# The stretch up to the first mixture-of-experts unit, rewoven, with constant matmuls and later weight splits

**Trace summary.** The page is one execution under the profiler, slowest core; times in us unless marked ns, Lnnn a source line. Parts: engine busy times, 40 slices in busy tenths (PEclk is TensorE's granted clock), DMA queues, the critical chain, the costliest instruction groups (busy, mean ns, idle before and its releaser), DMA issues.

```text
span 262.9 us, 4209 instructions
## 1 busy us (share of the span) xinstructions
PE 223.6 (85%) x1633; PEld 169.8 (65%) x1633; DVE 168.8 (64%) x341; ACT 141.9 (54%) x299; POOL 27.1 (10%) x25
## 2 busy tenths in 40 slices
PE   3987168996587888998899989889999989999995
PEld 3484111343432475686579968766998889989995
DVE  2549979677578519887882697969348788350112
ACT  4138800661167137348876655786786865665530
POOL 8300000000050000300000240000016200000000
PEclk9979755599655899999999999999999999999999
DMA  6900970000000900000000000000000000000000
GB/s 163 407 0 5 246 309 3 1 0 2 3 0 5 234 3 0 0 3 1 1 2 2 0 20 4 2 0 2 0 2 1 22 0 0 4 20 2 0 2 20
DMA packets 5297, 9.82 MB, mean 37 GB/s; under 512 B 598, under 2 KB 4254, under 8 KB 5022
## 3 DMA queue, kind: packets, MB, share of 16 engines
q1 hardware_dynamic: 5278, 9.56, 12.4%
HBM read 5.84 MB, written 0.52 MB: 24 GB/s over the span
## 4 chain that ended last, share of the span: by engine, by line
PE 46%; DVE 14%; ACT 9%; POOL 3%; issue 2%; DVEq 0%; ACTq 0%; POOLq 0%
PE PB L559 16%; PE PB L452 5%; PE PB L539 5%; DVE nmax L971 4%; PE PB L541 4%; PE PB L540 4%; ACT hT L819 3%; ACT pT L751 3%; POOL early L215 3%; PE PB L442 3%; PE PB L501 2%; PE PB L424 2%; DVE early L1016 1%; DVE early L1006 1%; PE PB L463 1%
## 5 line engine op out<-in xcount | busy, mean ns | idle before, releaser
L819 ACT ACTIVATE hT<-PB,early_in 128x256 f32<-128x256 f32 x128 | 51.0, 474 | 30.2 <-PE PB L541 29.9
L559 PE MATMUL PB<-w,hT 128*128 128x128 f32 x512 | 63.0, 276 | 0.0
L559 PEld LDWEIGHTS PB<-w,hT 128*128 128x128 f32 x512 | 60.2, 192 | 0.4
L971 DVE TENSOR_REDUCE nmax<-PB 128x1 f32<-128x512 f32 x64 | 40.6, 685 | 11.9 <-PE PB L424 11.2
L751 ACT ACTIVATE pT<-PB 128x512 f32<-128x512 f32 x64 | 35.1, 595 | 16.6 <-PE PB L442 16.2
L539 PE MATMUL PB<-x2h,w1h 128*128 128x256 f32 x128 | 40.8, 319 | 2.6 <-ACT hT L819 2.0
L424 PE MATMUL PB<-qkst 96*128 96x512 bf16 x64 | 27.2, 469 | 10.6 <-DMA qkst<-parts 6.7
L540 PE MATMUL PB<-x2l,w1h 128*128 128x256 f32 x128 | 35.7, 279 | 0.0
L541 PE MATMUL PB<-x2h,w1l 128*128 128x256 f32 x128 | 35.7, 279 | 0.0
L442 PE MATMUL PB<-qkst 99*128 99x256 bf16 x128 | 27.1, 330 | 7.7 <-ACT pT L751 7.5
L1104 DVE SCALAR_TENSOR_TENSOR xT<-PB,comb,xT 128x128 f32<-128x128 f32 x48 | 14.6, 346 | 29.4 <-PE PB L559 29.1
(11 more groups left out here) (137 smaller groups left out, 256.2 us busy)
## 6 DMA issues: line engine op xcount, KB each, us to landing
qkst<-parts SPq DMA_DIRECT2D x12, 256.0 KB, 4.6
hT<-in_w SPq DMA_DIRECT2D x1, 2048.0 KB, 10.2
w<-in_w SPq DMA_DIRECT2D x1, 2048.0 KB
late_in<-in_late SPq DMA_DIRECT2D x1, 718.0 KB, 6.2
xT<-in_xT SPq DMA_DIRECT2D x2, 256.0 KB, 4.1
out<-xT SPq DMA_DIRECT2D x4, 128.0 KB, 1.8
early_in<-in_early SPq DMA_DIRECT2D x1, 278.5 KB, 2.9
cond_in<-in_cond SPq DMA_DIRECT2D x1, 96.5 KB, 2.5
```

Of the source, the lines that this page charges most:

```text
L559: last = mm(PB[:, OUTB[e], t * P:(t + 1) * P], hT[:, k % RING, f, t * P:(t + 1) * P], w2[:, e, f, :], start=(f == 0), stop=(f == FT - 1))
L819: go(hT[:, k % RING, f, :], PB[:, HIDB + f // 2, (f % 2) * UT:(f % 2 + 1) * UT], ACT.Gelu_apprx_tanh, bias=early_in[:, EARLY["b1"]][:, e * ...
L971: v_.tensor_reduce(nmax[:, u, i, h:h + 1], PB[:, MAXB + n % 2, :], AX.X, ALU.max, negate=True).then_inc(s["smax_red"], 1)
```

**Old kernel.**

| | before |
|---|---|
| time, median of 3 runs | 262.75 us (262.71 to 265.31) |
| the profiled execution | 264.71 us |
| its span | 262.9 us, 4209 instructions |
| PE, DVE, ACT busy | 223.6 us (85%), 168.8 us (64%), 141.9 us (54%) |
| chain that ended last | PE 46%, DVE 14%, ACT 9%, POOL 3% |
| granted TensorE clock, mean | 0.907 |

**Task.**

```python
x = x + L0_ffn(L0_cond(x, cond))   # modulated linear with clip; LayerNorm, q/k/v whose input
                                   # width halves with each 128-token group; attention with 8 heads
                                   # over 512 keys; output weight, residual
x = x + L1_ffn(L1_cond(x, cond))   # modulated linear; attention among the 16 heads of one token
                                   # (16 x 16 scores); modulated linear; 8 experts 128-512-128,
                                   # combined with the gates of the top 2
# L1_ffn: every expert is computed for every token
for e in range(8):
    h = gelu(x @ W1[e] + b1[e])
    output += (h @ W2[e] + b2[e]) * combine_w[..., e:e + 1]
```

**Change tried.**

- Matmuls of a constant tile of ones with itself, whose result nobody reads (`keep_busy`), stand in PE's program: 32 in the wait for the W1 copies, 22 in the wait for the stacked operands, one after each `max_scores` tile of the first seven heads of unit 0, one after each head of `prob_scores` of unit 1.
- The order on PE in units 0 and 1 is new: `max_scores` of unit 1 starts earlier, and the values of unit 0 come in halves between scores; those of unit 1 come after 6 of 8 heads.
- The attention of unit 1 has a PSUM bank of its own (7), that of the other units stays in bank 4.
- The reciprocals are spread by matmuls with 32 output rows, from `rec` directly; the copy on ACT and its tile `rbc` go.
- `attn_out` takes all 128 rows; the block of the output weight holds zeros there.
- `w1_low` of chunks 1 to 3 comes after `normalise(1)`, about 30 us later, and waits for W1 are put at the experts that use each chunk.
- The value products of unit 0 signal after each half tile; `start_output` transposes x1 instead of multiplying it by the identity.

```diff
+        def bank_of(u):
+
+            return OUTB[0] if u == 1 else SMALL
+
...
+            def keep_busy(n, bank):
+
+                for _ in range(n):
+                    mm(PB[:, bank, 0:P], ones[:, :], ones[:, :], start=True, stop=True)
+
+            def max_scores(u, h, spare=0):
 
                 for i in range(TU):
                     n = (u * H0 + h) * TU + i
@@ -423,6 +437,7 @@
                         pe.wait_ge(s["smax_red"], n - 1)
                     mm(PB[:, MAXB + n % 2, :], qst[0:STACK, h, queries(u, i)], kst[0:STACK, h, :],
                        start=True, stop=True).then_inc(s["smax_ps"], 1)
+                    keep_busy(spare, SPAREB)
...
-            def values(u, g):
+            def values(u, g, key_tiles=range(NT)):
 
                 b = u // HALVES
                 pe.wait_ge(s["exp_ok"], (u * H0 + (g + 1) * GROUP) * 2)
-                for kt in range(NT):
+                for kt in key_tiles:
                     for hh in range(GROUP):
-                        last = mm(PB[PAD * hh:PAD * (hh + 1), SMALL, 0:UT], vaug[:, b * NT + kt, g * GROUP + hh, :],
+                        last = mm(PB[PAD * hh:PAD * (hh + 1), bank_of(u), 0:UT], vaug[:, b * NT + kt, g * GROUP + hh, :],
                                   pT[:, g, hh, kt, :], start=(kt == 0), stop=(kt == NT - 1), skip_group_check=True,
                                   tile_position=(0, PAD * hh))
-                last.then_inc(s["pv_ps"], 1)
+                if kt == NT - 1:
+                    last.then_inc(s["pv_ps"], 1)
...
-                pe.wait_ge(s["rbc_ok"], u + 1)
+                pe.wait_ge(s["rec_ok"], u + 1)
                 for g in range(NG):
                     for t in range(TU):
                         at = g * UT + t * P
-                        last = tr(PB[:, SMALL, at:at + P], rbc[:, t, g, :], ident)
+                        for hh in range(GROUP):
+                            last = mm(PB[PAD * hh:PAD * (hh + 1), bank_of(u), at:at + P], rec[:, t, g, hh:hh + 1].to_broadcast([P, PAD]), ident,
+                                      start=True, stop=True, skip_group_check=True, tile_position=(0, PAD * hh))
...
+                        if u == 0 and r % (H1 // VALUE_STEPS) == 0:
+                            pe.wait_ge(s["value_ok"], value_steps(0, t) - VALUE_STEPS + r // (H1 // VALUE_STEPS) + 1)
...
-                    mm(PB[:, INITB, t * P:(t + 1) * P], x1T[:, ucols(u, t)], ident, start=True, stop=False)
-                    last = mm(PB[:, INITB, t * P:(t + 1) * P], combT[:, t * P:(t + 1) * P], b2[:, :], start=False, stop=True)
+                    mm(PB[:, INITB, t * P:(t + 1) * P], x1T[:, ucols(u, t)], ident, start=(t == 0), stop=False, is_transpose=True, skip_group_check=True)
+                for t in range(TU):
+                    last = mm(PB[:, INITB, t * P:(t + 1) * P], combT[:, t * P:(t + 1) * P], b2[:, :], start=False, stop=(t == TU - 1), skip_group_check=True)
...
+                if u == 0 and e % EC == 0:
+                    pe.wait_ge(s["w1_ok"], e // EC + 1)
...
+            pe.wait_ge(s["sdem_ok"], 1)
+            for c in range(E // EC):
+                pe.wait_ge(s["w1_high"], c + 1)
+                keep_busy(8, SMALL)
+            pe.wait_ge(s["kparts_ok"], B)
+            keep_busy(7, SMALL)
+            pe.wait_ge(s["vaug_b"], 1)
+            keep_busy(6, SMALL)
+            pe.wait_ge(s["vaug_b"], B)
+            keep_busy(9, SPAREB)
             pe.wait_ge(s["kones"], 1)
             pe.wait_ge(s["st_ld0"], 16 * PARTS)
             for h in range(GROUP + 1):
-                max_scores(0, h)
-            pe.wait_ge(s["sdem_ok"], 1)
+                max_scores(0, h, 1)
             pe.wait_ge(s["identb_ok"], 1)
             max_rows(0)
-            for h in range(GROUP + 1, H0):
-                max_scores(0, h)
-
-            pe.wait_ge(s["vaug_b"], 1)
+            for h in range(GROUP + 1, H0 - 1):
+                max_scores(0, h, 1)
+
             pe.wait_ge(s["nm_ld0"], 16 * TU)
-            prob_scores(0, range(0, 4))
+            prob_scores(0, range(0, 2))
+            max_scores(0, H0 - 1)
+            prob_scores(0, range(2, 4))
+            max_scores(1, 0)
+            prob_scores(0, range(4, 6))
             pe.wait_ge(s["nmT_ok"], 1)
             max_rows(1)
-            max_scores(1, 0)
-            prob_scores(0, range(4, 6))
             max_scores(1, 1)
             prob_scores(0, range(6, 8))
             max_scores(1, 2)
             pe.wait_ge(s["nm_ld1"], 16 * TU)
-            for h in range(GROUP, H0):
-                prob_scores(0, (2 * h, 2 * h + 1))
-                if h < GROUP + 3:
-                    max_scores(1, h - 1)
-
+            prob_scores(0, range(8, 10))
+            max_scores(1, 3)
+            prob_scores(0, range(10, 12))
             pe.wait_ge(s["nmT_ok"], 2)
-            values(0, 0)
+            max_scores(1, 4)
+            values(0, 0, range(0, 2))
+            prob_scores(0, range(12, 14))
+            max_scores(1, 5)
+            values(0, 0, range(2, 4))
+            prob_scores(0, range(14, 16))
             max_scores(1, 6)
             pe.wait_ge(s["oraw_ok"], 1)
-            values(0, 1)
+            values(0, 1, range(0, 2))
             max_scores(1, 7)
+            values(0, 1, range(2, 4))
             denominators(0)
             reciprocals(0)
             max_rows(2)
             attn_out(0)
             keys(0)
             pe.wait_ge(s["nm_ld2"], 16 * TU)
-            prob_scores(1, range(0, 2 * H0))
-            pe.wait_ge(s["K2_ok"], 1)
+            for h in range(GROUP + 2):
+                prob_scores(1, (2 * h, 2 * h + 1))
+                keep_busy(1, SPAREB)
             values(1, 0)
+            for h in range(GROUP + 2, H0):
+                prob_scores(1, (2 * h, 2 * h + 1))
+                keep_busy(1, SPAREB)
             pe.wait_ge(s["oraw_ok"], NG + 1)
             values(1, 1)
             denominators(1)
+            reciprocals(1)
 
             mix_back(0)
             mix_out(0)
-            reciprocals(1)
+            attn_out(1)
+            gate_scores(0)
             pe.wait_ge(s["st_ld1"], 16 * PARTS)
             pe.wait_ge(s["nmT_ok"], 3)
             max_scores(2, 0)
-            gate_scores(0)
             pe.wait_ge(s["glog_ok"], 1)
-            pe.wait_ge(s["vaug_b"], B)
             pe.wait_ge(s["ld_moe"], 32)
-            pe.wait_ge(s["w1_ok"], E // EC)
             pe.wait_ge(s["w1_high"], E // EC)
...
-            def spread_reciprocals(u):
-                act.wait_ge(s["rec_ok"], u + 1)
-                if u:
-                    act.wait_ge(s["rb_ps"], u)
-                go(rbc[:, :, :, :].rearrange("p t g (h d) -> p (t g h) d", h=GROUP),
-                   rec[:, :, :, :].rearrange("p t g h -> p (t g h)").unsqueeze(2).to_broadcast([P, TU * H0, PAD]), ACT.Copy).then_inc(s["rbc_ok"], 1)
...
+                else:
+                    act.wait_ge(s["w1_ok"], k + 1)
...
-            probs(0, range(0, 4))
+            probs(0, range(0, 6))
             max_rows(1)
-            probs(0, range(4, 2 * H0))
+            probs(0, range(6, 14))
             take_values(0, 0)
+            probs(0, range(14, 16))
             take_values(0, 1)
-            spread_reciprocals(0)
             max_rows(2)
-            probs(1, range(0, 12))
+            probs(1, range(0, 14))
+            take_values(1, 0)
             mix_exp(0)
-            probs(1, range(12, 2 * H0))
-            take_values(1, 0)
+            probs(1, range(14, 16))
             take_values(1, 1)
             mix_back(0)
-            spread_reciprocals(1)
...
+                    for i in range(VALUE_STEPS):
+                        value_products(v_, t, i * H1 // VALUE_STEPS, H1 // VALUE_STEPS).then_inc(s["value_ok"], 1)
...
-            w1_low(1)
-            w1_low(2)
             denominators(0)
-            w1_low(3)
             dve.wait_ge(s["st_ld0"], 16 * PARTS)
             normalise(0)
             first_residual(0)
@@ -1141,16 +1170,18 @@
             mix_sums(0)
             mix_weights(0)
             mix_values(0, 0)
+            denominators(1)
             mix_values(0, 1)
-            denominators(1)
+            normalise(1)
+            w1_low(1)
             split_x2(0)
             gate_logits(0)
+            first_residual(1)
+            w1_low(2)
+            w1_low(3)
             row_max(2, range(0, 1))
-            normalise(1)
-            row_max(2, range(1, 2))
             gating(0)
-            first_residual(1)
-            row_max(2, range(2, 3))
+            row_max(2, range(1, 3))
```

More of the change, by code:

```diff
@@ L46 @@
 EC = 2
+VALUE_STEPS = 2
 def columns(*fields):
@@ L79, in build @@
         MAXB, PROBB, SMALL, HIDB, INITB, OUTB = 0, 2, 4, 5, 2, (7, 1, 7, 1, 7, 1, 7, 2)
+        SPAREB = 6
         ones = sb("ones", [P, P])
@@ L124, in build @@
         rec = sb("rec", [P, TU, NG, GROUP])
-        rbc = sb("rbc", [P, TU, NG, P])
         smax = sb("smax", [P, TU, H1])
@@ L188, in build @@
```

(60 more changed lines are left out.)

**Predicted.** Up to the first experts no engine is full; PE's order and clock set the pace. Four terms sum to 14 us; after givebacks a little under 11 us remains, later units hardly change: 252.0 us, range 247.5 to 257.5.

**Outcome.** Slower: a run takes 2.5% more time than it did.

The changed kernel takes 271.06 us (median of 4 runs, 269.54 to 271.63) against 263.64 us of the kernel before (4 runs); the ratio is 1.0252, 95% interval 1.0209 to 1.0295. It is slower by 2.5%. The profiled execution took 271.63 us, its span is 269.7 us, 6.8 us longer than the span before.

What follows compares the result with a forecast made beforehand.

Steps and rivals of the forecast that it cites:

- four gains: Path up to the first experts: scores at full clock, values between scores, splits and copy moved, second attention; sum 14 us.
- gave back 3.3: Costs set against the gains: two low splits before the gates 2.3 us, constant matmuls and 32-row spreading about 1 us.
- the cost of the two low splits between gate logits and gates: First experts: two low splits now lie there on a DVE that limits, given back as 2.3 us.
- the spreading: Spreading of the reciprocals with 32 output rows; with the constant matmuls it was to cost about 1 us.
- The step that the clock is 0.50 for most of the time to 86 us: Before the first experts: PE nearly idle at 26 to 32 us, and from there its granted clock mostly 0.50.
- the 1.5 us for output weight and keys: Part of the third term: output weight and keys at full clock gain 1.5 us.
- First to third terms: Scores of units 0 and 1; unit 0's values in PE's slack; low splits, ACT's copy, output weight and keys.
- scores at full clock: First term: unit 0's maxima and joined scores of units 0 and 1, beside a nearly full DVE, gain about 2 us.
- values between scores: Second term: unit 0's values, twice 1.93 us at full clock, go into PE's slack between scores; 2.5 us credited.
- splits and ACT's copy: Third term: two low splits (2.36 us) ahead of the reciprocals and ACT's copy (0.63 us), 3 us together.
- Fourth term: Second attention: unit 1's values and mix_back go into gaps, DVE's chain ends this part, 5 us earlier.
- The slower end: Clock stays half, constants delay scores, DVE gets maxima later, low splits hold up gates: about 266 us; slower, chance 0.03.

**Why the prediction was wrong.**

The prediction was 252.0 us (range 247.5 to 257.5); the kernel took 271.06. It summed four gains to 14 us and gave back 3.3. Between the two traces 10.7 us of gain were forecast and 6.8 us were lost, 17.5 us apart: 3.9 of them at the start, 3.6 up to the keys of the second attention, 7.9 from there to the mix (the sum of the 16 products of unit 0), 1.7 from the split of x2, the experts' input, to the first down matmul (with the second weight), and 0.4 behind it.

**The main cause of the measured slowdown is DVE's order ahead of unit 2's score maxima.** The change put two low splits of W1 (2.35 us) and, further, the whole gate computation ahead of maxima that PE's next score tiles wait for, with up matmuls behind those scores in PE's order. PE stood still for 2.64 and 1.94 us, its clock fell from 1.00 to 0.50 for about 10 us (102 to 112 us), and the stretch from the split of x2 to the first down matmul grew from 16.5 to 20.5 us. With the splits in gaps of DVE and the maxima of head 1 (the second head) ahead of the gates again, all else as in the changed kernel, it took 264.13 us, ratio 0.9991 (0.9953 to 1.0030) instead of 1.0252, and the stretch 15.4 us. The step of the prediction that failed here is the cost of the two low splits between gate logits and gates: 2.3 us, their own length, where the stretch lost 4.0 against the kernel before and 5.2 against the run with both undone. It did not see that the maxima of head 1 moved behind the gates, nor that the clock would be at 0.50 during and after PE's waits. With the splits alone moved the ratio was still 1.0173, so the gates' place is a part of its own.

**The second cause is the constant matmuls ahead of the first score**, which the prediction priced, together with the spreading, at about 1 us. They cost 4.87 us there in the profiled execution (3.7 to 5.7 us in the traces of four kernels that have all 54): 54 of them at 0.228 us are 12.3 us, and from 26.9 us to the first score of the kernel before it was 7.3 us. Their size was to be had from the trace before: eight down matmuls of the same shape, 16 records, took 1.95 us there, 0.244 us each. The sum was not made. With 22 of them taken out the kernel took 266.31 us, ratio 1.0103; with both causes taken out 261.74 us, ratio 0.9859 (0.9780 to 0.9939), faster than before. That is still 9.7 us above the forecast, which these two costs therefore do not explain: the gains were credited too high as well.

**The clock.** The step that the clock is 0.50 for most of the time to 86 us and that constants would bring it to full was right in direction: with them it was 1.00 from 26 to 68 us. It missed that the clock can fall elsewhere. At 68 us it fell as before (PE works in short pieces around the norm of unit 0 and was busy 1.32 us of the two from 68 us on), so the 1.5 us for output weight and keys did not come. At about 85 us it fell to 0.50 for some 10 us, most of which the kernel before ran at 1.00, and at about 102 us it fell where the kernel before kept it.

**First to third terms** (scores at full clock 2 us, values between scores 2.5, splits and ACT's copy 3, output weight and keys 1.5, together 9 us). Measured: from the first score to the keys 38.97 us became 33.58, so 5.4 us. The mechanism was right and the size was not. From the reciprocals to the keys the gain was 0.66 us (6.54 to 5.88): ACT's 0.63 us and nothing from the clock. The rest of that stretch gave 4.7 us of the expected 6.9; in it unit 0's scores twice waited for the DMA of the maxima (0.29 and 0.75 us), and where the rest of the shortfall of 2.2 us lies is not shown.

**Fourth term** (values and `mix_back` in the gaps, 5 us earlier). It came out as 2.9 us later. This is the largest miss, and the greater part of it is the clock: values of unit 1 3.06 us, denominators 1.86, `mix_back` 5.29, at 0.50. With the low splits moved elsewhere and nothing changed on this stretch, but the clock at 1.00, it took 20.72 us, 1.3 less than before the change and 4.2 less than in the changed kernel. So at full clock the new order gained 1.3 us, not 5. Two places of the order stand out. ACT's exponential came later in DVE's chain (idle 2.30 us for 0.70; 2.47 at full clock); what that cost by itself was not measured. And in DVE's new order the denominators of unit 1 stand ahead of the second tile's products: 2.01 us of idling in the changed kernel, under 0.2 at full clock. The Trainium skill, "PSUM — Partial Sum Buffer", section "Engine vs sequencer instructions", calls VectorE's queue a strict FIFO; the trace agrees, since the inputs of those products were ready and they did not pass. With that order put back alone, again at full clock, the stretch took 19.45 us, and the kernel was no faster (ratio 1.0272): 1.7 us went back ahead of the split of x2, and the waits for the maxima stayed.

**The slower end** was given at 266 us with a chance of 0.03, on the condition that the clock stays at half. The kernel was slower with the clock at full over the scores, so the condition was the wrong one; that the low splits would hold up the gates was the right part of it. What stays open is why the clock fell at about 85 us in the changed kernel and at another time, or not at all, in kernels with the same instructions there. Whether the constants after the first score pay for themselves is open as well: without any constant the ratio was 1.0181 (1.0097 to 1.0266), with 54 of 76 it was 1.0103 (1.0044 to 1.0163), and these intervals overlap.

**What to carry to other kernels.**

When work is moved later on an engine that runs in program order, ask which engine waits for what now stands behind it, and expect more than the wait where the waiting engine is TensorE, since its clock may fall during it: 2.35 us of DVE work and maxima moved behind a gate computation cost 5.2 us in their stretch here, and the kernel without them took 6.9 us less. Filler matmuls in a wait are work in the queue: multiply their number by the measured length of one and compare with the gap they are to fill, and leave them short of it (54 filled 12.3 us of a gap of 7.3; 32 ended 0.8 us before the operands came and kept the clock at 1.00 to 62 us). A rise of the mean clock (0.907 to 0.943) or of PE's busy share is no gain by itself.

**What the runs showed of the hardware.**

The clock of the same program differs from execution to execution, and the time with it. The ten executions of the kernel with splits and maxima put right had mean granted clocks of 0.973 (262.54 and 262.59 us), 0.972 (263.33 us), 0.966 (263.96 to 264.22 us) and 0.959 to 0.961 (265.44 to 265.97 us): 3.4 us of spread with no other difference. The same values of unit 1, behind the same idle 1.24 us, took 3.06 us in the changed kernel and 1.93 us in the traces of the kernel with 22 constants fewer, of that with the splits alone moved, and of that with the maxima put right too. From the keys to the mix, with the same order throughout, these four traces have 24.89, 22.56, 20.72 and 22.46 us. In the kernel with the mix's order put back the clock was 0.57 at 56 to 60 us, ahead of anything that the edit touches, where the changed kernel had 1.00. So a difference of two single traces ahead of the first experts, of up to some 4 us, may be clock and not cause; the ratios of several runs carry the verdicts above.
